# Scores, values and turned probabilities in groups of two units per visit, in a transformer tower kernel

### What is the reference?

```python
def layer(h, p):                       # h: (32, 256, 128), H = 8 heads of K = 64, F = 512, all float32
    q = (h @ wq + bq_).reshape(b, s, H, K).transpose(0, 2, 1, 3)
    k = ...; v = ...                   # in the same way
    scores = jnp.einsum('bhqk,bhsk->bhqs', q, k) * scale
    scores = jnp.where(causal, -jnp.inf, scores)
    attn = jax.nn.softmax(scores, axis=-1)
    o = jnp.einsum('bhqs,bhsk->bhqk', attn, v)
    o = o.transpose(0, 2, 1, 3).reshape(b, s, H * K)
    h = h + (o @ wo + bo_)
    ff = jax.nn.relu(h @ w1 + b1_) @ w2 + b2_
    return (h + ff, None)
```

### Which lines change?

The unit of work is now a head pair (group of two units): both units' scores in one visit, then the values of the previous head pair in one go, then one turn with a piece on either side for each unit. Scores and turned probabilities of a unit share two banks. `feed_sum` comes a pair later. `hidden_lo` is made by GpSimd instead of VectorE, and the value piece `v1` is copied by VectorE instead of ScalarE. The diff, cut to its core:

```diff
-    SLOTS = {0: OWN, 1: [("v", 0), ("v", 1)], 2: [("k", 0), ("q", 0)], 3: [("v", 2), ("v", 3)],
-             4: [("k", 1), ("q", 1)], 5: [("f", 0), ("f", 1)], 6: [("f", 2), ("f", 3)], 7: [("k", 2), ("q", 2)]}
+    GROUPS = {0: OWN + [("v", 0), ("v", 1)], 1: [("k", 0), ("q", 0), ("v", 2), ("v", 3)],
+              2: [("f", 0), ("q", 1), ("f", 1), ("k", 1)], 3: [("f", 2), ("q", 2), ("f", 3), ("k", 2)]}
...
-        score_ps = [pool.bank(f"score{h}") for h in range(2)]
-        turn_ps = [pool.bank(f"turn{b}") for b in range(2)]
+        unit_ps = [[pool.bank(f"unit{u}{b}") for b in range(2)] for u in range(2)]
...
         # gpsimd
+            def hidden_lo_of(g, n):
+                gp.wait_ge(hidden_hi_made, g * FS + (n + 1))
+                gp.tensor_tensor(hidden_lo[:, n, :], hidden[:, n % 2, :], hidden_hi[:, n, :].bitcast(F32),
+                                 ALU.subtract).then_inc(hidden_lo_made, 1)
...
             def pair(g, has_prev, gathers):
-                for k in range(UNITS):
...
+                for j in range(JS):
+                    for k in (2 * j, 2 * j + 1):
+                        ...   # the four multiplications of unit k, as before
+                    if j > 0:
+                        O_lo_of(g * JS + (j - 1), j - 1)
+                    elif has_prev:
+                        O_lo_of(g * JS - 1, JS - 1)
+                    if has_prev and j >= 2:
+                        for n in (2 * j - 4, 2 * j - 3):
+                            hidden_lo_of(g - 1, n)
...
         # tensor
             def scores(g, k, parity):
...
-                if not (known(g, 0) and k == 0):
-                    pe.wait_ge(masked, unit * 4)
+                if not (known(g, 0) and k < 2):
+                    pe.wait_ge(turned_out[0], unit - 1)
+                    pe.wait_ge(turned_out[1], unit - 1)
...
-                for k in range(UNITS):
-                    run = pieces_of(k, has_prev, has_next)
-                    scores(g, k, parity)
...
-                        piece(run[0], at, base, of_pair)
...
-                        turn(g, k - 1, embed and k <= 4)
...
-                            output_projection(g - 1, old_sets, [2 * (k - 2), 2 * (k - 2) + 1])
-                    if k >= 2:
-                        values(g, k - 2, parity)
...
-                        feed_sum(g - 1, old_sets, [2 * (k - 6), 2 * (k - 6) + 1])
-                    if run:
-                        piece(run[1], at, base, of_pair)
+                for j in range(JS):
+                    scores(g, 2 * j, parity)
+                    scores(g, 2 * j + 1, parity)
+                    if j > 0:
+                        values(g, j - 1, parity)       # both units of the head pair
                     elif has_prev:
+                        values(g - 1, JS - 1, 1 - parity)
+                    if j < 2 and has_prev:
+                        output_projection(g - 1, old_sets, [2 * j, 2 * j + 1])
+                    if j >= 2 and place not in ("start", "early"):
+                        feed_sum(g - 2, oldest_sets, [2 * j - 4, 2 * j - 3])
+                    at = run(GROUPS[j][0], at)
+                    turn(g, 2 * j, embed and j < 2)
+                    at = run(GROUPS[j][1], at)
+                    at = run(GROUPS[j][2], at)
+                    turn(g, 2 * j + 1, embed and j < 2)
+                    at = run(GROUPS[j][3], at)
...
         # vector (scalar is regrouped in the same way)
+                for j in range(JS):
+                    mask_scores(g, 2 * j)
+                    mask_scores(g, 2 * j + 1)
...
+                    invert(g, 2 * j)
+                    if j > 0:
+                        take_heads(g, j - 1)
...
+                    if j == 1 and has_prev:
+                        residual_1(g - 1)
+                    if j == 3 and has_oldest:
+                        residual_2(g - 2)
+                    invert(g, 2 * j + 1)
+                    at = take(GROUPS[j][0], at)
...
+                    take_turned(g, 2 * j)
+                    at = take(GROUPS[j][1], at)
...
+                    at = take(GROUPS[j][2], at)
...
+                    take_turned(g, 2 * j + 1)
+                    at = take(GROUPS[j][3], at)
```

More of the change, by code:

```diff
@@ L255, in known, with present @@
         return isinstance(g, int) and g == value
-    def pieces_of(k, has_prev, has_next):
-        return [x for x in SLOTS[k] if x in OWN or (has_prev if x[0] == "f" else has_next)]
+    def present(kind, has_prev, has_next):
+        return kind in OWN or (has_prev if kind[0] == "f" else has_next)
     def pieces_by_place(has_prev, has_next):
-        return [x for k in range(UNITS) for x in pieces_of(k, has_prev, has_next)]
+        return [x for j in range(JS) for x in GROUPS[j] if present(x, has_prev, has_next)]
     def piece_base(g):
@@ L381, in stream @@
             pair(0, 0, "start", 0, embed=True)
[L382 removed]
+            pair(0, 1, "early", 1, embed=True)
+            with eng.Fori(1, PAIRS // 2 - 1) as r:
+                pair(0, r * 2, "", 0, embed=True)
                 pair(0, r * 2 + 1, "", 1, embed=True)
[L384 to L385 removed]
             pair(0, PAIRS - 2, "", 0)
             pair(0, PAIRS - 1, "last", 1)
[L388 removed]
             with eng.Fori(1, L - 1) as layer:
[L390 removed]
+                pair(layer, in_register(layer * PAIRS), "first", 0)
+                pair(layer, in_register(layer * PAIRS + 1), "second", 1)
+                with eng.Fori(1, PAIRS // 2 - 1) as r:
+                    pair(layer, in_register(layer * PAIRS + r * 2), "", 0)
                     pair(layer, in_register(layer * PAIRS + r * 2 + 1), "", 1)
[L392 removed]
+                pair(layer, in_register(layer * PAIRS + PAIRS - 2), "", 0)
                 pair(layer, in_register(layer * PAIRS + PAIRS - 1), "last", 1)
[L394 to L395 removed]
+            pair(L - 1, TOTAL - PAIRS, "first", 0)
+            pair(L - 1, TOTAL - PAIRS + 1, "second", 1)
+            with eng.Fori(1, PAIRS // 2 - 1) as r:
+                pair(L - 1, in_register(r * 2 + (TOTAL - PAIRS)), "", 0)
                 pair(L - 1, in_register(r * 2 + (TOTAL - PAIRS + 1)), "", 1)
[L397 removed]
+            pair(L - 1, TOTAL - 2, "", 0)
             pair(L - 1, TOTAL - 1, "end", 1)
@@ new lines, in pair @@
+                for j in range(JS):
+                    for k in (2 * j, 2 * j + 1):
+                        count = settled(gp, g * UNITS + (k + 1))
+                        gp.wait_ge(zeroed, 2)
+                        gp.wait_ge(inverted, count)
+                        for q, (a, b) in enumerate(PARTS):
+                            gp.tensor_scalar(probs[k % 2][:, a:b], probs[k % 2][:, a:b],
+                                             inverse[k % 2][:, q:q + 1], 1.0, ALU.mult, ALU.mult)\
+                              .then_inc(normed, 1)
+                    if j > 0:
[5 more added lines that the diff above has]
+                            hidden_lo_of(g - 1, n)
+                    if gathers and j >= 2:
+                        for t in (2 * j - 4, 2 * j - 3):
+                            add_position(g + 3, t)
+                    if gathers and 1 <= j < 3:
+                        for t in (2 * j - 2, 2 * j - 1):
+                            gp.wait_ge(turned, (g * UNITS + t) * 2 + 1)
+                            gather(g + 3, t)
@@ L467, in _ @@
             O_lo_of(TOTAL * JS - 1, JS - 1)
+            for n in range(FS):
+                hidden_lo_of(TOTAL - 1, n)
         @block.tensor
@@ L506, in scores @@
                         rows = slice(h * HEAD, (h + 1) * HEAD)
-                        last = pe.matmul(score_ps[h][:, at:at + width], Q[rows, j, first:first + P],
+                        last = pe.matmul(unit_ps[k % 2][h][:, at:at + width], Q[rows, j, first:first + P],
                                          K[rows, j, s:s + width], start=True, stop=True)
@@ L533, in turn @@
                 for h in range(2):
-                    last = pe.transpose(turn_ps[0][:, h * SEQ:h * SEQ + P],
+                    last = pe.transpose(first_ps[:, h * SEQ:h * SEQ + P],
                                         own[:, (4 + h) * P:(5 + h) * P], ident[:, :])
                 last.then_inc(turned, 1)
[L538 to L545, removed]
-                    pe.wait_ge(O_made, g * JS + j)
[L547 to L561, removed]
@@ new lines, in values @@
+            def values(g, j, parity):
+                if j == 0:
+                    wait_projection(pe, g, ("v", 2))
+                    wait_projection(pe, g, ("v", 3))
+                if not (known(g, 0) and j == 0):
+                    pe.wait_ge(O_made, g * JS + j)
+                pe.wait_ge(turned_out[1], g * UNITS + (2 * j + 2))
+                pe.wait_ge(turned_out[0], g * UNITS + (2 * j + 2))
+                for s in range(2):
+                    PT = probsT[s]
+                    at = s * SEQ
+                    for h in range(2):
```

(135 more changed lines are left out.)

110 lines of the change are left out of this document (27 added, 83 removed).

### What does the profiler show before the change?

How to read it: one execution, slowest core, us unless ns; L and a number is a source line. 1 busy time by engine, 2 the same in 40 slices (tenths; PEclk the granted TensorE clock), 3 DMA queues, 4 the chain that set the end, 5 groups by cost and what they waited for, 6 DMA issues and landing times. The chain is left out here.

```text
span 3414.9 us, 72217 instructions
## 1 busy us (share of the span) xinstructions
PE 3197.0 (94%) x19816; PEld 2266.9 (66%) x19816; DVE 2284.2 (67%) x7573; ACT 2030.8 (59%) x6319; POOL 1488.6 (44%) x2586
## 2 busy tenths in 40 slices
PE   6999999999999999999999999999998577799999
PEld 4666666666666666666666666666664322499998
DVE  4777777777777777777777777777775655533333
ACT  4666666666666666666666666666664443344443
POOL 5666666555555555455455554545553232000000
PEclk9999999999999999999999999999999799899999
DMA  2000000000000000000000000000000000000000
GB/s 52 8 7 7 7 7 7 1 20 1 0 1 0 0 0 1 21 1 0 0 1 0 1 2 1 0 0 0 1 0 4 0 0 25 1 10 9 9 9 12
DMA packets 23055, 19.54 MB, mean 6 GB/s; under 512 B 3768, under 2 KB 19760, under 8 KB 22832
## 3 DMA queue, kind: packets, MB, share of 16 engines
q1 hardware_dynamic: 20784, 13.10, 1.3%
q0 software_dynamic: 2048, 4.20, 0.8%
HBM read 13.09 MB, written 4.19 MB: 5 GB/s over the span
## 5 line engine op out<-in xcount | busy, mean ns | idle before, releaser
L449 POOL TENSOR_SCALAR lay_probs<-lay_probs,lay_inverse 128x256 f32<-128x256 f32 (+1 forms) x2048 | 939.6, 476 | 947.9 <-DVE lay_inverse L717 947.1
L898 ACT ACTIVATE lay_probs<-lay_probs,lay_least 128x256 f32<-128x256 f32 (+1 forms) x2048 | 905.2, 443 | 251.0 <-DVE lay_least L708 248.4
L708 DVE CUSTOM_DVE_ANT_0 lay_probs<-lay_ps_score,lay_mask 128x256 f32<-128x256 f32 (+1 forms) x2048 | 606.6, 351 | 399.8 <-PE lay_ps_score L507 335.1
L507 PEld LDWEIGHTS lay_ps_score<-lay_K,lay_Q 64*128 64x128 f32 x4096 | 352.5, 186 | 212.8 <-issue 174.9
L507 PE MATMUL lay_ps_score<-lay_K,lay_Q 64*128 64x256 f32 (+1 forms) x4096 | 472.9, 349 | 4.9 <-DVE lay_least L708 2.4
L421 POOL TENSOR_TENSOR lay_O_lo<-lay_O,lay_O_hi 128x512 fp32r<-128x512 f32 x256 | 348.1, 1360 | 192.3 <-ACT lay_O_hi L920 191.3
L722 DVE COPY lay_probsT<-lay_ps_turn 128x512 f32<-128x512 f32 x512 | 349.0, 682 | 65.5 <-PE lay_ps_turn L534 65.3
L898 ACT ACTIVATION_READ_ACCUMULATOR lay_probs<-lay_probs,lay_least 128x1 f32 x2048 | 383.1, 187 | 0.0
L884 ACT ACTIVATE lay_Q<-lay_ps_piece,lay_bias_qkv 128x512 f32<-128x512 f32 x256 | 174.4, 681 | 278.3 <-PE lay_ps_piece L474 278.3
L553 PE MATMUL lay_ps_head<-lay_probsT,lay_V 128*64 128x256 f32 x2048 | 335.4, 406 | 0.1
L1899 DVE SCALAR_TENSOR_TENSOR exp_total<-exp_ps_y,exp_route_now,exp_total 128x128 f32<-128x128 f32 x512 | 144.2, 344 | 272.0 <-PE exp_ps_y L1815 272.0
(11 more groups left out here) (289 smaller groups left out, 6390.1 us busy)
## 6 DMA issues: line engine op xcount, KB each, us to landing
out<-exp_total SPq DMA_DIRECT2D x16, 256.0 KB, 2.3
first_raw<-in_L_tok_W SPq DMA_DIRECT2D x8, 256.0 KB, 4.8
first_raw_q<-in_L_tok_Wq SPq DMA_DIRECT2D x4, 256.0 KB, 2.7
first_raw_k<-in_L_tok_Wk SPq DMA_DIRECT2D x4, 256.0 KB, 2.9
first_raw_v<-in_L_tok_Wv SPq DMA_DIRECT2D x4, 256.0 KB, 3.7
first_raw_o<-in_L_tok_Wo SPq DMA_DIRECT2D x4, 256.0 KB, 4.6
all_expert_w<-in_L_ffn_w SPq DMA_DIRECT2D x1, 1024.0 KB, 5.4
all_expert_w<-in_L_ffn_w SPq DMA_DIRECT2D x8, 128.0 KB, 4.7
```

The lines of the kernel that those rows point to most:

```text
L449: gp.tensor_scalar(probs[k % 2][:, a:b], probs[k % 2][:, a:b], inverse[k % 2][:, q:q + 1], 1.0, ALU.mult, ALU.mult)\
L507: last = pe.matmul(score_ps[h][:, at:at + width], Q[rows, j, first:first + P], K[rows, j, s:s + width], start=True, stop=True)
L708: dve.tensor_tensor_reduce(out=probs[k % 2][:, a:b], in0=score_ps[h][:, own:own + width], in1=mask[:, 2 * P - width:2 * P], scale=SCALE, s ...
L898: act.activation(own, own, ACT.Exp, bias=least[k % 2][:, q:q + 1], scale=-1.0, accum_out=sums[k % 2][:, q:q + 1]).then_inc(exped, 1)
```

### What were the times without the change?

| what | before |
|---|---|
| median of 3 runs (lowest to highest) | 3417.2 us (3410.84 to 3422.74) |
| the profiled execution: its time, its span | 3416.69 us, 3414.9 us |
| PE (TensorE) busy, whole span | 3197.0 us, 94% |
| VectorE, ScalarE, GpSimd busy, whole span | 67%, 59%, 44% |
| stretch 60 to 1500 us (layers): PE busy | 1389.90 of 1440 us |
| stretch 1500 to 2500 us (layers): PE, VectorE, ScalarE, GpSimd busy | 975.98, 741.91, 667.45, 510.32 of 1000 us |
| granted TensorE clock in both stretches | 1.00 |

### Faster or slower?

New time over old: 0.9544, so faster.

| | before | after |
|---|---|---|
| median, us | 3415.28 (3410.84 to 3422.74) | 3259.74 (3257.87 to 3263.76) |
| ratio, 95% interval | | 0.9544 (0.9524 to 0.9564) |
| span of the profiled execution, us | 3414.9 | 3256.0 |
| start of the first pair's scores to those of the last, us | 2520.8 | 2368.5 |
| an ordinary pair (the shorter of each two) in layers 1 to 3, us | 38.8 | 35.3 |

The account below looks back on a forecast made before the run. The prediction took TensorE to bound the layers. From 3417 us it took 154 for fewer visits, added 32 for passages inside them, took 35 for waits and added 20 for new waits: 3280 us, range 3235 to 3345 us.

Parts of the forecast that it names:

- TensorE bounds the layers: In the layers: TensorE is busy 975.98 of 1000 us, so its time on a pair counts, about 40 us, 64 times.
- A visit to the divided array costs 0.20 us, 0.10 in and 0.10 out: On TensorE: sixteen visits a pair become four, removing twelve times 0.20 us, 2.4 us a pair, 154 us in all.
- Inside a visit the passage from scores to values costs 0.10 to 0.15 us: On TensorE: scores now pass straight to values, four times a pair, which gives back 25 to 40 us.
- 154 - 32 = 122: On TensorE: 154 us saved by fewer visits, less 32 us given back for passing from scores to values.
- TensorE's waits change by -35 + 20 us: In the layers: 35 us of TensorE's waits go, and 20 us is allowed for new ones.
- The wait of 26.6 us before the first feed-forward piece: On TensorE: it should go, as that piece now stands in a later group than the residual it reads.
- the waits for GpSimd before the same turns: On TensorE before the turns: 28.8 us before the change, and should mostly stay small.
- The named danger, late in-order copies in every group: Copies of turned probabilities and pieces come late; TensorE stands 0.75 us or more in 256 groups, 192 us, ending near 3430 us.

### Why was the prediction right in the whole, with two terms that missed?

The prediction was 3280 us, range 3235 to 3345 us, with faster at 0.93; the time is 3259.74 us, from 3415.28 us.

The main cause of the gain is that TensorE changes less often between three kinds of work, the full array, the scores (64 rows) and the values (64 columns): three changes a head pair instead of eight, about 0.96 us less in each of 256 head pairs.

- **TensorE bounds the layers, and its spacing is what counts: right.** The gain appears as an ordinary pair of 35.3 instead of 38.8 us, with the same 19816 matmuls.
- **A visit to the divided array costs 0.20 us, 0.10 in and 0.10 out: wrong by half.** That is the delay that full-array matmuls beside a visit show, and as much again lies inside it: the second pair of scores matmuls starts 0.32 us after the first instead of 0.22, and after the last pair 0.21 us pass instead of 0.11. Both together, full array to scores costs 0.20 us, scores to full array 0.21, full array to values 0.15, values to full array 0.21. A visit with scores alone thus costs 0.41 us, one with values alone 0.35 us.
- **Inside a visit the passage from scores to values costs 0.10 to 0.15 us: right.** It costs 0.15 us. From one unit's scores to the next unit's, or from values to values, there is no such cost, and that is what the regrouping uses: both units' scores take 1.51 us together against twice 0.85, and both units' values 1.45 against twice 0.80 us.
- **What the runs show of the two terms together.** The changes of kind of a head pair took 1.52 us before and take 0.56 us now; over 256 head pairs that is 246 us where the prediction had 154 - 32 = 122. Moving only the values directly behind the scores in the old kernel (16 visits to 8) took 0.20 us off every unit (0.21 + 0.15 saved, 0.15 added) and made it 89 us faster; moving them out of the visit in the new kernel cost 63 us. With one extra matmul of 0.23 us between the two units' scores the stretch grew by 0.62 us, 0.39 of it for leaving the scores and coming back, and the kernel took 131 us more than the changed one.
- **TensorE's waits change by -35 + 20 us: wrong.** The wait of 26.6 us before the first feed-forward piece did go. But the waits for GpSimd before the same turns, which the sum had falling by about 8 us, rose from 28.8 to 62.5 us. And of the 246 us only 156 arrived, so waits and what follows them grew by about 90 us. Beyond ordinary pairs the layers lost 76 us before and 145 after. Two causes were shown. First, at every start of a round (two pairs) in the loops of layers 0 to 2 VectorE stood (2.8 and 1.1 us in the round that starts near 1505 us) while its code was transferred again, and TensorE then waited up to 3.2 us and ran on at half clock for a while; shifting VectorE's code by 50 instructions took the transfers out of three loops, put them into the fourth, and made the kernel 45 us faster. The old kernel had the same transfers in all four loops, and its rounds lost only 1 to 2 us, against 4.5 us in the new one; that the old order hid the stall, as a unit's transposes came a whole unit after its scores, is read from the order and was not tried. Second, in layer 0 the embedding gathers stood on GpSimd in the second and third group of a pair, the third of which also has two of the new hidden_lo; moving them one group earlier made it 34 us faster. The lower clock after waits is part of the 90 us: the granted clock was 0.97, 0.99 and 0.98 in layers 0 to 2, where the old kernel had 0.99 and then 1.00. An estimate from these figures (0.03 of 605 us, 0.01 of 631 and 0.02 of 597, less 0.01 of the old 655) is about 30 us, and less where TensorE stood waiting anyway.
- **The named danger, late in-order copies in every group: it did not come in general.** The waits for VectorE's copies were 25.0 us in all, 22.2 of them in layer 0, where VectorE's subtraction for h_lo takes 3.50 us instead of 0.68. How near it was shows a kernel with the sum passes between the two units' scores: 161 us slower than the changed one. Its rows show the first unit's reciprocal behind the second unit's masks.

The two misses, 124 us more gain and about 105 us more loss, nearly cancel; the middle of the forecast was close by that luck, not by its terms. What part of the rest of the waits belongs to which engine stays open.

The Trainium skill, page "TensorEngine Tiling (Array Packing)", section "Key Properties", says that "changing tiling mode (not just tile) drains the TensorE". The trace agrees in all five changes seen here, 0.15 to 0.21 us each, the one from 64-row to 64-column matmuls (0.15 us) among them.

### What carries over to other kernels?

Where TensorE is the limit and small matmuls use a divided array, count the visits and join them, like with like first; read the price from the distances between starts on both sides of a change (here 0.15 to 0.21 us a change of kind), not from busy times and not from one side alone. Before taking slack out of a chain through other engines, look for what was hiding in it: idle time "issue" (no wait that the profile shows) at loop starts, and work that one engine gets in a lump. If a loop body on an engine is some hundred instructions long (328 here), look at the instruction transfers in the trace, as the place of the body in the program can decide.

### What did the runs show of the hardware?

- The bodies of VectorE's loops in layers 1 and 2 and in the last layer are 328 instructions long each and differ in their place in the program. In one place a round brought five 8 KB instruction transfers and stalls, in the other none, and 50 instructions ahead of them swapped the two. This fits blocks of 128 instructions (8 KB), of which a body across three stays and one across four does not; where the blocks begin was inferred from the loops of both kernels, and the shift came out as that forecast. The Trainium skill, page "Runtime: NRT & Kernel Launch", section "Instruction fetch mechanics", says that a taken branch to code outside the window held forces a transfer before execution can go on; the trace agrees (2.77 us), but with transfers of 8 KB, where the page has blocks of 16 KiB (256 instructions).
- A VectorE subtraction of two SBUF operands took 0.68 us beside GpSimd's multiplications and 3.50 us when the first of two GpSimd subtractions of two SBUF operands began 0.44 us after it (twelve of twelve in layer 0); when one began 0.07 to 0.32 us after it, it took 0.68 to 0.90 us. The Trainium skill, page "SBUF — State Buffer", section "SBUF: two separate sides", calls the port pair that both share an exclusive lock, held by whichever engine starts first for its whole instruction. The rows agree that one engine can hold the other off; but in the slow cases VectorE's instruction is the one that is shown to start first, and it ended 0.54 us after two GpSimd instructions in a row. Why is open.
- Short full-array matmuls (the transposes) before long ones cost nothing: the next two starts come after 0.03 and 0.31 us instead of 0.11 and 0.23. So the price at a visit is that of the change of kind, not of short matmuls.
- After a wait of 3.24 us the granted clock of TensorE was 0.59 from 1513 to 1517 us, and passes started 0.43 us apart instead of 0.23, so a wait there costs more than its length.
